# Window attention with an FFT branch: score operands loaded into zeroed tiles instead of stored masked

### What does this kernel compute?

```python
q, k, v = split(einsum('bnc,dc->bnd', xw, w_qkv) + b_qkv)   # 16 channels each
q = heads(q) * hc ** -0.5                                    # 4 heads of 4 channels
k, v = heads(k), heads(v)
sim = einsum('bhic,bhjc->bhij', q, k) + pos_emb
out = einsum('bhij,bhjc->bhic', softmax(sim), v)
```

### Which lines change?

`blocks` and the `blocks` masks go. The three parts have a buffer each and are stored once, unmasked. The channels are reordered in the weights, so that those of one mask stand together. The operand is now two tiles, `q_op` and `k_op`, zeroed once at the start (even images on VectorE, odd ones on GpSimd), and 24 loads of 64 KB for each image write the places that are not zero. For image 0 SyncE issues the query loads and ScalarE the key loads. Image 0 is one piece. All side tasks have new places in the turns.

```diff
-PIECES = [(0, 0, GRP), (0, GRP, CH)] + [(i, 0, CH) for i in range(1, IMAGES)]
+PIECES = [(i, 0, CH) for i in range(IMAGES)]
+LOADS = [(pair, o, b) for part in range(3) for pair in range(len(PAIRS)) for o in range(2) if PAIRS[pair][o] == part for b in range(2)]
+READ = 16 * len(LOADS)
...
-        qk_rows = nc.dram_tensor("qk_rows", [B, P, 3, 2 * CH * TOK], BF16, kind="Internal").ap()
+        qk_rows = nc.dram_tensor("qk_rows", [B, 3, 2, HALF, R, CH * TOK], BF16, kind="Internal").ap()
...
-        qk_parts = sb("qk_parts", [P, 2, CH * TOK], BF16)
-        qk_blocks = sb("qk_blocks", [P, 3, CH, 2, TOK], BF16)
-        qk_op = [sb(f"qk_op{n}", [KQ, R, 2, CH, 2, TOK], BF16) for n in range(2)]
+        qk_parts = sb("qk_parts", [P, 3, CH * TOK], BF16)
+        q_op = [sb(f"q_op{n}", [KQ, R, CH, 2, TOK], BF16) for n in range(2)]
+        k_op = [sb(f"k_op{n}", [KQ, R, 2, CH, TOK], BF16) for n in range(2)]
...
+        def load_part(eng, n, part, sides):
+
+            i, _, _ = PIECES[n]
+            eng.wait_ge(*part_out(n, part))
+            for pair, o, b in LOADS:
+                if PAIRS[pair][o] == part and o in sides:
+                    channels = slice(b, HALF, 2) if o == 0 else slice(8 * b, 8 * b + 8)
+                    into = slice(channels.start * len(PAIRS) + pair, (channels.stop - 1) * len(PAIRS) + pair + 1, len(PAIRS) * (channels.step or 1))
+                    if o == 0:
+                        eng.dma_start(q_op[i % 2][into, :, :, b].rearrange("c r u x -> c (r u) x"),
+                                      qk_rows[i, part, o, channels].rearrange("c r (u x) -> c (r u) x", x=TOK)).then_inc(rows_in[n % 2], 16)
+                    else:
+                        eng.dma_start(k_op[i % 2][into, :, b].rearrange("c r u x -> c r (u x)"), qk_rows[i, part, o, channels]).then_inc(rows_in[n % 2], 16)
...
+                sides = (0,) if i == 0 else (0, 1)
                 for part in range(3):
...
+                    sp.wait_ge(sm[f"part{part + 1}_ready"], n + 1)
+                    sp.dma_start(qk_rows[i, part].rearrange("o c r n -> r (o c) n"), qk_parts[:, part, :]).then_inc(part_out(n, part)[0], 16)
+                for part in range(3):
+                    load_part(sp, n, part, sides)
...
-                    qs, ks = (qk_op[i % 2][:, r, o_, u].rearrange("p h i -> p (h i)") for o_ in range(2))
+                    qs, ks = q_op[i % 2][:, r, u].rearrange("p b i -> p (b i)"), k_op[i % 2][:, r, :, u]
...
-                spread_rest(0)
+                load_part(act, 0, 0, (1,))
+                load_part(act, 0, 1, (1,))
+                load_part(act, 0, 2, (1,))
...
+            nc.gpsimd.memset(q_op[1][:, :, :, :, :].rearrange("p r u b x -> p (r u b x)").bitcast(F32), 0.0).then_inc(sm["odd_set"], 1)
+            nc.gpsimd.memset(k_op[1][:, :, :, :, :].rearrange("p r b u x -> p (r b u x)").bitcast(F32), 0.0).then_inc(sm["odd_set"], 1)
...
-                blocks(n, 0)
...
-                blocks(n, 1)
-                blocks(n, 2)
...
+            v_.memset(q_op[0][:, :, :, :, :], 0.0).then_inc(sm["even_set"], 1)
+            v_.memset(k_op[0][:, :, :, :, :], 0.0).then_inc(sm["even_set"], 1)
```

More of the change, by code:

```diff
@@ L50 @@
 KQ = len(PAIRS) * HALF
-SP_PAIRS = 3
 KX = W // 2
@@ L56 @@
 BANK = 512
-PIECES = [(0, 0, GRP), (0, GRP, CH)] + [(i, 0, CH) for i in range(1, IMAGES)]
-READ = 16 * sum(1 if q == k else 2 for q, k in PAIRS)
+PIECES = [(i, 0, CH) for i in range(IMAGES)]
+LOADS = [(pair, o, b) for part in range(3) for pair in range(len(PAIRS)) for o in range(2) if PAIRS[pair][o] == part for b in range(2)]
+READ = 16 * len(LOADS)
 GN_EPS = 1e-5
@@ L148, in shape_constants @@
     out["odd_head"] = (head % 2 == 1)[:, None]
-    is_q = p % 32 < HALF
-    out["blocks"] = np.stack([np.where(is_q, head % 2 == x, head // 2 == x) for x in range(2)], 1)
     out["re_rows"] = np.where(p < H, 1.0 / HWC, 0.0)[:, None]
@@ L177, in lay_out @@
     out = {"conv": w.reshape(P, -1)}
+    m = np.arange(2 * HALF)
+    by_sets = m // HALF * HALF + m // 8 % 2 * 8 + m % 2 * 4 + m // 2 % 4
     wqk = np.zeros((P, G, 32), f)
     for g in range(G):
-        wqk[g * C:g * C + HALF, g] = a["w_qkv"][:2 * HALF].T
+        wqk[g * C:g * C + HALF, g] = a["w_qkv"][by_sets].T
     wv = np.zeros((P, 2, R, 8), f)
@@ L191, in lay_out @@
     out["wx"] = wx.reshape(P, -1)
-    out["b_qk"] = np.tile(a["b_qkv"][:2 * HALF], R)[:, None]
+    out["b_qk"] = np.tile(a["b_qkv"][by_sets], R)[:, None]
     b_v = np.zeros((P, 1), f)
@@ L208 @@
     "ident": ("ident",),
-    "first": ("neg_mean_of", "avg_of", "qk_scale", "b_qk", "blocks", "wqk"),
+    "first": ("neg_mean_of", "avg_of", "qk_scale", "b_qk", "wqk"),
     "weights": ("conv",),
@@ L334, in build @@
             bn_ready smean_done dev_ready svar_done vareps_ready rstd_ready xn_ready
-            qk_done qkf_ready part1_ready rest_ready part2_ready part3_ready blocks_ready first0_out first1_out first2_out blocks0_out blocks1_out blocks2_out even_rows_in odd_rows_in xn_out xw_in sel_done xw_ready v_done v_ready
+            qk_done qkf_ready part1_ready rest_ready part2_ready part3_ready even_set odd_set first0_out first1_out first2_out parts0_out parts1_out parts2_out even_rows_in odd_rows_in xn_out xw_in sel_done xw_ready v_done v_ready
             z_done zs_ready z32_ready u_done us_ready f_done cos_ready ri_ready turns_ready ss_ready amp_ready den_ready
@@ L342, in build, with part_out, free_part @@
         rows_in = [sm["even_rows_in"], sm["odd_rows_in"]]
-        def blocks_out(n, part):
-            return (sm[f"first{part}_out"], 16) if n == 0 else (sm[f"blocks{part}_out"], 16 * n)
+        def part_out(n, part):
+            return (sm[f"first{part}_out"], 16) if n == 0 else (sm[f"parts{part}_out"], 16 * n)
+        def free_part(eng, n, part):
+            if PIECES[n][0] > 0:
+                eng.wait_ge(*part_out(n - 1, part))
+            if PIECES[n][0] == 1 and n > 1:
+                eng.wait_ge(*part_out(0, part))
         def free(eng, name, count):
@@ L441, in spread_rows @@
                     sp.wait_ge(sm["s_done"], CH * (i - 1))
-                if n == 2:
-                    sp.wait_ge(rows_in[1], READ)
                 if n >= 2:
                     sp.wait_ge(rows_in[n % 2], READ * (n // 2))
-                cols = slice(first * 2 * TOK, end * 2 * TOK)
+                if i < 2:
+                    sp.wait_ge(sm[("even_set", "odd_set")[i]], 2)
+                sides = (0,) if i == 0 else (0, 1)
                 for part in range(3):
[L448 to L452, removed]
+                    sp.wait_ge(sm[f"part{part + 1}_ready"], n + 1)
+                    sp.dma_start(qk_rows[i, part].rearrange("o c r n -> r (o c) n"), qk_parts[:, part, :]).then_inc(part_out(n, part)[0], 16)
+                for part in range(3):
+                    load_part(sp, n, part, sides)
             def spread_tokens(i):
@@ L753, in turn @@
                 start = 0 if cur == 0 else None
[L754 to L759, removed]
@@ L760, in turn @@
-                run(tasks, at("s13 l14 s11 f15 l12"), cur, lambda: inverse_kx(cur, 0))
-                run(tasks, at("l13 l14 l11 s15 l14"), cur, lambda: inverse_kx(cur, 1))
-                run(tasks, at("f0 f0 f0 f0 f0"), start, lambda: warm(4, 1))
-                run(tasks, at("f12 l13 l11 l14 l14"), nx2, lambda: mean_of_squares(nx2))
-                run(tasks, at("f3 s3 f4 s4 s4"), nxt, lambda: dft_rows(nxt))
-                run(tasks, at("l0 f4 f4 m3 l1"), cur, lambda: values(cur, 1))
@@ L766, in turn @@
[L766 to L776, removed]
+                run(tasks, at("s6 m6 s7 l8 f14"), prev, lambda: output_att(prev, 0))
@@ new lines, in turn @@
+                run(tasks, at("m8 m8 s9 s3 s3"), nx2, lambda: conv(nx2, 1))
+                run(tasks, at("f12 s12 l11 l14 l14"), nx2, lambda: mean_of_squares(nx2))
+                run(tasks, at("s15 l15 s15 s15 s15"), nx2, lambda: project_qk(nx2))
+                run(tasks, at("m0 m0 m0 m0 s7"), None if cur is not None else prev, lambda: warm(10))
+                run(tasks, at("f10 f10 l10 l10 l10"), nx2, lambda: mean_of_means(nx2))
+                run(tasks, at("s2 l3 f5 l2 l1"), cur, lambda: values(cur, 1))
@@ new lines, in turn @@
+                run(tasks, at("m7 s4 s5 s7 l13"), prev, lambda: output_rest(prev))
+                run(tasks, at("l13 l13 l13 s15 s15"), nxt, lambda: values(nxt, 0))
+                run(tasks, at("f9 s9 s8 l13 l13"), nxt, lambda: dft_cols(nxt, 0))
+                run(tasks, at("l3 s3 f4 s4 s4"), nxt, lambda: dft_rows(nxt))
+                run(tasks, at("f0 f0 f0 f0 f0"), start, lambda: warm(4, 1))
+                run(tasks, at("s6 s0 f1 m2 l3"), prev, lambda: inverse_ky(prev))
+                run(tasks, at("s4 s5 s5 s15 s15"), nx2, lambda: mean(nx2))
@@ new lines, in turn @@
+                run(tasks, at("f10 l11 m9 l3 l3"), nxt, lambda: dft_cols(nxt, 1))
+                run(tasks, at("l13 l14 s11 f15 l12"), cur, lambda: inverse_kx(cur, 0))
```

(128 more changed lines are left out.)

### What did one profiled run look like?

The page is one execution under the profiler, slowest core; times in us unless marked ns, Lnnn a source line. Parts: engine busy times, 40 slices in busy tenths (PEclk is TensorE's granted clock), DMA queues, the critical chain, the costliest instruction groups (busy, mean ns, idle before and its releaser), DMA issues.

```text
span 225.2 us, 5728 instructions; the slowest of 8 cores (217.3 to 225.2 us)
## 1 busy us (share of the span) xinstructions
PE 199.4 (89%) x2187; PEld 156.2 (69%) x2187; DVE 181.4 (81%) x367; ACT 158.5 (70%) x287; POOL 101.4 (45%) x164
## 2 busy tenths in 40 slices
PE   6579598987999959999999999989999998999990
PEld 1335356756758846998768879978888887878670
DVE  1035497976999967799999999999879999997971
ACT  2238535397889884699886789679989988977400
POOL 0001041589287870637365566458836381530000
PEclk9999999999999997999999999999999999999999
DMA  3990049895389993007199930199990000003003
GB/s 75 274 321 21 5 133 275 148 256 77 70 300 222 210 190 42 3 1 231 64 242 216 242 42 3 28 303 210 222 224 3 3 0 4 0 4 70 26 0 93
DMA packets 24763, 27.33 MB, mean 121 GB/s; under 512 B 14048, under 2 KB 19552, under 8 KB 24736
## 3 DMA queue, kind: packets, MB, share of 16 engines
q1 hardware_dynamic: 24128, 26.51, 49.3%
q10 hardware_dynamic: 608, 0.46, 0.9%
HBM read 17.78 MB, written 9.18 MB: 120 GB/s over the span
## 4 chain that ended last, share of the span: by engine, by line
PE 33%; DVE 24%; DMA 14%; issue 9%; ACT 5%; SPq 4%; POOL 0%; DVEq 0%; ACTq 0%; POOLq 0%
DMA qk_op<-qk_rows 9%; PE t_ps L674 7%; PE s_ps L663 7%; DMA qk_rows<-qk_blocks 5%; DVE smax L1288 5%; PE o_ps L685 4%; DVE prob L1297 4%; DVE att_r L1321 3%; DVE qk_blocks L1229 3%; PE s_ps L666 3%; PE a_ps L641 3%; PE a_ps L709 3%; SPq L385 2%; PE a_ps L650 2%; SPq L386 2%
## 5 line engine op out<-in xcount | busy, mean ns | idle before, releaser
L900 ACT ACTIVATE prob<-prob 128x512 f32<-128x512 f32 x64 | 40.3, 630 | 15.2 <-DVE prob L1297 14.8
L1288 DVE TENSOR_REDUCE smax<-s_ps 128x8 f32<-128x512 f32 x64 | 43.2, 675 | 7.3 <-PE s_ps L666 7.0
L1297 DVE TENSOR_TENSOR prob<-s_ps,smax 128x512 f32<-128x512 f32 x64 | 43.8, 684 | 1.5
L906 ACT ACTIVATE probT<-t_ps 128x512 f32<-128x512 f32 x64 | 37.7, 589 | 9.9 <-PE t_ps L674 9.4
L663 PE MATMUL s_ps<-c_ident,c_middle 128*128 128x128 f32 x256 | 40.9, 283 | 3.9 <-DMA qk_op<-qk_rows 3.8
L674 PE MATMUL t_ps<-c_ident,prob 128*128 128x128 f32 x256 | 40.0, 279 | 4.2 <-ACT probT L906 3.4
L663 PEld LDWEIGHTS s_ps<-c_ident,c_middle 128*128 128x128 f32 x256 | 29.0, 145 | 11.3 <-issue 5.3
L674 PEld LDWEIGHTS t_ps<-c_ident,prob 128*128 128x128 f32 x256 | 27.5, 142 | 8.4 <-issue 5.6
L666 PE MATMUL s_ps<-qk_op 96*128 96x128 bf16 x256 | 25.1, 220 | 0.0
L685 PE MATMUL o_ps<-probT,v_op 128*32 128x128 f32 x512 | 20.8, 279 | 0.3 <-ACT probT L906 0.3
L666 PEld LDWEIGHTS s_ps<-qk_op 96*128 96x128 bf16 x256 | 20.0, 98 | 0.8
(11 more groups left out here) (152 smaller groups left out, 405.4 us busy)
## 6 DMA issues: line engine op xcount, KB each, us to landing
qk_op<-qk_rows SPq DMA_DIRECT2D x24, 256.0 KB, 9.3
qk_rows<-qk_blocks SPq DMA_DIRECT2D x9, 512.0 KB, 4.8
qk_op<-qk_rows SPq DMA_DIRECT2D x6, 512.0 KB, 7.5
out<-out_sb SPq DMA_DIRECT2D x8, 256.0 KB, 6.4
xin<-x SPq DMA_DIRECT2D x6, 256.0 KB, 7.7
qk_op<-qk_rows SPq DMA_DIRECT2D x8, 192.0 KB, 6.1
qk_rows<-qk_blocks SPq DMA_DIRECT2D x3, 384.0 KB, 5.9
c_last<-in_last SPq DMA_DIRECT2D x1, 913.0 KB, 11.5
```

The costliest lines, as they stand in the source:

```text
L900: a(prob[:, u % RING, :], prob[:, u % RING, :], ACT.Exp).then_inc(sm["prob_ready"], 1)
L906: a(probT[:, (CH * i + u) % PROBT_BUFFERS, :], t_ps[:, :], ACT.Copy).then_inc(sm["probT_ready"], 1)
L1288: st.did(v_.tensor_reduce(smax[:, u % 2, :], seg, AX.X, ALU.max))
L1297: v_.tensor_tensor(prob[:, u % RING, :].rearrange("p (a j) -> p a j", j=TOK), seg, smax[:, b, :].unsqueeze(2).to_broadcast([P, 2 * R, TOK] ...
```

### How fast was the old version?

| | before |
|---|---|
| time, median of 3 runs | 226.76 us (226.08 to 227.4) |
| the profiled execution's own time | 227.01 us |
| its span, slowest core | 225.2 us (cores 217.3 to 225.2) |
| TensorE busy | 199.4 us, 89% |
| VectorE busy | 181.4 us, 81% |
| ScalarE busy | 158.5 us, 70% |
| GpSimd busy | 101.4 us, 45% |
| mask products, L1229 | 30, 11.8 us on VectorE |
| DMA | 24,763 packets, 27.33 MB |
| TensorE waiting for the score operand | 3.8 us in 2 waits |

### What was predicted before the run?

Two waits for the score operand were taken to bound the kernel, with TensorE nearly always busy elsewhere. 226.8 - 3 (wait) - 1 (clock) - 1.5 (mask products) + 2 (image 0's start) = 223.3 us, between 217.5 and 229.5 us.

### Faster or slower?

New time over old: 1.097, so slower.

The changed kernel takes 248.64 us (247.94 to 249.62, 4 runs) where the kernel before takes 226.71 us: a ratio of 1.097, 95% interval 1.092 to 1.102. That is 22 us slower, and far outside the range of the prediction.

The account below looks back on a forecast made before the run.

Parts of the forecast that it names:

- the price of the transfers: New loads: 6,144 small packets at 28 ns on one of 16 engines, 10.8 us; key loads and stores some 6 us.
- The start of image 0: Image 0's loads, behind one whole store, land near 46 us; the first scores began at 40; 2 us more counted.
- the loads over two queues: Image 0's loads, behind one whole store and spread over two queues, were to land near 46 us.
- Image 1's operand: Parts ready near 58 us, 14.4 us of issues behind the last store, about 4 us to land: 77 us.
- TensorE no longer waits: 3 us less, and about 1 us from the clock: At image 1's operand: no wait of TensorE, 3 us less, and about 1 us less from the clock.
- The mask products: Later turns: 30 products leave a nearly full VectorE, TensorE stays the limit; 1.5 us less.
- forecast gain of 3.5 us: Whole kernel: all terms together take 226.8 us to 223.3 us.
- image 0's late start: Start of image 0: it loses its early quarter and four chunks must follow first; 2 us more.
- the missing wait and the clock: At image 1's operand: TensorE no longer waits, 3 us less, and about 1 us from the clock.
- The strongest way to a slower kernel: 128-byte loads take twice the 64-byte packets' time: image 0 starts near 51 us, image 1 lands at 84 or later; 230 us.

### Why was the prediction wrong?

**The main cause.** The changed kernel takes 248.6 us instead of 226.7 us because its new transfers keep only some of the 16 DMA engines at work. The store of a part of the queries and keys walks DRAM with a dimension of 4 outermost, and 256 KB then need 6.2 to 6.5 us at a DMA share near a quarter, longer than the 5.0 us in which 512 KB landed before. With only that store's outermost dimension made 128 (its rows land mixed up, its bytes and packets are the same) it lands in 2.0 us, the kernel takes 228.4 us against 225.4 us of the kernel before, and the ratio falls from 1.097 to 1.013. A busy engine moves as much either way, 24.5 GB/s in the last stretch of a narrow store (102 GB/s at a share of 0.26) and 23.5 GB/s with 128 outermost (252 GB/s at 0.67), so it is the number of engines that changed. One part stays open: at 102 GB/s, 256 KB would take 2.6 us, but in the first microseconds of the narrow store the rate was 25 to 57 GB/s at the same share, and no run shows why. With only the loads widened from 8 to 16 channels (half of the places are then not the right ones) it takes 235.3 us (ratio 1.042); with both, 227.2 us against 227.0 us (ratio 0.999). The two gains overlap, as each edit alone lets most operands arrive in time. TensorE waits four times, 15.5 us, in the changed kernel, once, 3.2 us, with the loads widened, and never with the store's walk changed.

The Trainium skill bears on this, page "DMA: Bandwidth & Descriptors", section "Why a DMA increments its semaphore by 16 and not by 1": the number of engines for a transfer is the largest one up to 16 that divides the slowest dimension, other than 1, of both sides. By that rule these stores get 4 engines and the loads 8. The trace agrees for the stores, with a share of 0.26. For the loads it agrees in kind: with 16 channels the kernel takes 13 us less, and with the store's 128 rows outermost in both runs, the share over half microseconds of image 1's loads is 0.76 at most with 8 channels and 0.92 to 1.14 in six of them with 16; that there are 8 engines it does not show. The same section says that on these queues it is always the lowest-numbered engines, so that stores and loads would crowd the same ones; the profile doesn't tell engines apart, and no run here shows it.

**The step that failed** is the price of the transfers. The prediction took 28 ns for a small packet "on one of 16 engines" from the trace, and spread all new transfers over 16 engines: 10.8 us for the small packets, 6 us for the rest, the last load landing about 4 us behind the last issue. The 28 ns charge the small packets also with the wide ones of the same window, most of its 1.70 MB, and yet were not too low: over image 1's loads the changed kernel spent 23 ns of engine time for each packet. This is its queue over those 24.2 us: packets, MB, share of 16 engines' time.

```profile
q1 hardware_dynamic: 7342, 2.39, 43.5%
```

With the loads at an eighth of their bytes one run took 236.5 us, about the 235.3 us of all bytes with 16 channels outermost. What was off was the number of engines, and it stood in the diff: `"o c r n -> r (o c) n"` with r = 4, and 8 channels for each load.

**The start of image 0**, forecast at 46 us, came at 52.4 us (40.0 before), both counted to the first product of queries and keys. Two things made it. The first store held the loads until 33.4 us, and ScalarE with them: it stands in its queue between two tasks, waits for the store and then issues 12 key loads. These are its rows in the changed kernel (start, duration, and in brackets the idle time before):

```profile
28.07 0.87 ACT L862 ACTIVATE zs<-a_ps 128x256 f32<-128x256 f32 x2 [0.26 <-PE a_ps L585]
33.44 9.01 ACTq L393 DMA_DIRECT2D k_op<-qk_rows  x12
42.50 0.68 ACT L871 ACTIVATE us<-a_ps 128x264 f32<-128x264 f32 x2 [13.55 <-issue]
```

and with the store's 128 rows outermost:

```profile
29.77 0.87 ACT L862 ACTIVATE zs<-a_ps 128x256 f32<-128x256 f32 x2 [0.26 <-PE a_ps L585]
30.67 8.87 ACTq L393 DMA_DIRECT2D k_op<-qk_rows  x12
39.59 0.67 ACT L871 ACTIVATE us<-a_ps 128x264 f32<-128x264 f32 x2 [8.95 <-issue]
```

The prediction counted the loads over two queues as a help and did not see that one of them belongs to an engine that image 0's Fourier branch needs: `us` came at 42.5 us, 8 us later than before:

```profile
34.39 0.67 ACT L866 ACTIVATE us<-a_ps 128x264 f32<-128x264 f32 x2 [3.63 <-PE a_ps L589]
```

With 128 rows outermost in the store and 16 channels in the loads the scores begin at 45.9 us, which is the 46 us of the forecast.

**Image 1's operand**, forecast for 77 us, landed at 94 us. The bfloat16 parts of its queries and keys were ready at 66.8 us instead of 58 us, as image 0 had begun 12 us late; then came the narrow stores, the stalled issues (24 in 20.5 us, forecast 14.4 us at 0.6 us each; with the store's 128 rows outermost they take 16.7 us) and the last landing. So the term "TensorE no longer waits: 3 us less, and about 1 us from the clock" turned into four waits, and into a clock that fell with them: 0.83 of full speed from 90 to 100 us, where TensorE had waited 3.7 us (before, 0.83 from 80 to 90 us), that is, part of the time at the lower of the levels 1.2 and 2.4 GHz, and a core's mean of 0.948 instead of 0.990.

**The mask products.** Taking 30 instructions, 11.8 us, from VectorE was forecast at 1.5 us less. With the store's 128 rows outermost, where no operand is late, the stretch from image 1's first scores to image 3's last is 118.0 us (87.3 to 205.3), and 118.8 us before (85.2 to 204.0). That is less than 1 us, and one profile of each can't tell it from nothing: TensorE is the limit there, as the prediction said. With store and loads both widened the whole change, with half the bytes, no mask products and a later start, is worth nothing: 0.999 (0.995 to 1.003). So the forecast gain of 3.5 us missed in a second step as well. The sum had 2 us for image 0's late start against 4 us for the missing wait and the clock; with both widened the first scores of image 0 come 5.9 us later than before and those of image 1 at 85.1 us (85.2 before), so by then the late start had taken back all that the missing wait gave. The first products of images 0 and 1 before, and then with both widened:

```profile
39.98 0.39 PE L666 MATMUL s_ps<-qk_op 96*128 96x128 bf16 x4
...
85.18 0.63 PE L666 MATMUL s_ps<-qk_op 96*128 96x128 bf16 x4
```

```profile
45.87 0.39 PE L673 MATMUL s_ps<-k_op,q_op 96*128 96x128 bf16 x4
...
85.14 0.39 PE L673 MATMUL s_ps<-k_op,q_op 96*128 96x128 bf16 x4
```

**The strongest way to a slower kernel** that the prediction named (230 us) was a price of 128-byte packets twice that of 64-byte ones, with a start at 51 us and an operand at 84 us or later. Start and operand came as late as that, for another reason, but the sum of 230 us was too small as well: it let only the first operand be late. A slow path delays the next image's preparation too, and all four images paid.

The new places of the side tasks, which the prediction gave no price, have none that can be measured in the changed kernel: with the old ones it takes 248.0 us. With the transfers widened they were not tried.

### What carries over to other kernels?

Before you count bytes and packets, read the outermost dimension of both sides of every transfer: here a rearrangement that put 4 there made 256 KB slower than 512 KB had been, and beside it 8 instead of 16 in the loads cost 13 us. A DMA share that stands flat at a quarter while something waits for the DMA was the sign of it here, and a change of the walk alone, at the same bytes, tests it. When transfers are issued from an engine that also computes, add the wait in front of them and all of their issues to that engine's next task.

### What did the runs show of the hardware?

How long an issue on a queue takes depends on the path behind it. These rows sum up all query loads on SyncE's queue: durations in ns, least, median and greatest. In the changed kernel:

```profile
L390 SPq DMA_DIRECT2D q_op<-qk_rows x48: 643/654/3739, 33.4 to 189.1; - x48
```

and with the store's 128 rows outermost:

```profile
L390 SPq DMA_DIRECT2D q_op<-qk_rows x48: 638/644/1549, 32.2 to 170.0; - x48
```

The greatest falls from 3.7 us to 1.5 us; with loads of an eighth of the bytes behind the narrow store it is 1.4 us. So in these runs a busy DMA path shows up as long issues on the queue before a landing is late. The median hardly depends on the bytes (64 KB or 8 KB), but is a little less where the outermost dimension is 16 (594 ns for SyncE's key loads against 652 ns with 8). The issue of a 256 KB store goes the same way: a median of 585 ns with 4 outermost and 353 ns with 128.

Two ways to relieve the same path, 128 rows outermost in the store and 16 channels in the loads, took the ratio from 1.097 to 1.013 and to 1.042 alone, and to 0.999 together: 8.4 and 5.5 points alone, 9.8 together.
